# Two feed-forward units per attention head in place of three, and eighteen between the chunk loop and the first head in place of twelve

### What does this kernel compute?

```python
x = x + conv_mixer(group_norm(x))          # projection, depthwise 3x3 conv, silu, chunked scan, norm, gate, projection
t = to_tokens(x)                           # per image 1024 tokens x 192
t = t + attention(layer_norm(t))           # 6 causal heads of 32
n = layer_norm(t)
probs = softmax(n @ gate_w + gate_b)       # 4 experts, the best 2 kept and renormalised
h = gelu(einsum("bsd,edh->ebsh", n, w1) + b1)     # hidden size 768
y = einsum("ebsh,ehd->ebsd", h, w2) + b2
t = t + einsum("bse,ebsd->bsd", gates, y)
```

### What does the change do?

Six units move from the heads to the stretch between the chunk loop and the first head: each head has two units, and units 12 to 29 stand ahead of the first head. The places of the output additions and the gate rows follow: `add_outputs` of block 2 comes before the statistics of `x1`, that of block 3 before the maxima of the first head, that of block 4 behind them, and in the heads there are two (heads 2 and 5) in place of three (heads 1, 3 and 5). The work itself is the same.

```diff
-PER_HEAD = HT // 2
-FIRST_HEAD = 4 * HT
+PER_HEAD = HT // 3
+FIRST_HEAD = 5 * HT
...
 VectorE
+                if experts:
+                    add_outputs(it, 2)
                 row_stats(x1, "x1")
...
                 split_low("split1", qkv_in)
-                if experts:
-                    add_outputs(it, 2)
...
                     stack(0, j)
+                if experts:
+                    add_outputs(it, 3)
                 maxima(0)
                 if experts:
-                    add_outputs(it, 3)
+                    add_outputs(it, 4)
...
-                    if experts and h % 2 == 1:
-                        add_outputs(it, 4 + h // 2)
+                    if experts and h % 3 == 2:
+                        add_outputs(it, 5 + h // 3)
...
 GpSimd
-                    low_halves(it, range(2 * HT, 3 * HT + 1))
-                    pool.wait_ge(S["h_lo_ready"], prev(it, "h_lo_ready", 3 * HT + 1))
+                    low_halves(it, range(2 * HT, 20))
+                    pool.wait_ge(S["h_lo_ready"], prev(it, "h_lo_ready", 20))
...
 ScalarE
-                gelus(12)
+                gelus(12, 13)
                 for c in range(CH):
                     out_of(("yt", c), y_tok[:, c, :], bank(("yt", c))[:, 0:D_INNER])
                 root(0)
-                gelus(13, 14)
+                gelus(14, 15)
...
-                    gelus(15 + n)
+                    gelus(16 + n)
+                if experts:
+                    gate_row(it, 2)
                 for c in range(CH):
                     out_of(("x1", c), x1[:, c, :], bank(("x1", c))[:, 0:C_MODEL])
-                    if c == CPH - 1 and experts:
-                        gelu(it, 17)
-                        gate_row(it, 2)
+                    if c in (3, 5):
+                        gelus(18 + c // 5)
                 root(1)
-                gelus(18)
+                gelus(20)
                 split_high("split1", qkv_in)
-                gelus(19)
+                gelus(21)
...
-                gelus(20)
+                gelus(22, 23)
+                if experts:
+                    gate_row(it, 3)
                 for c in range(CH):
                     out_of(("v", c), v_tok[:, c, :], bank(("v", c))[:, 0:C_MODEL])
                     if c == CPH - 1:
-                        gelus(21)
-                gelus(22, 23)
+                        gelus(24)
+                gelus(25, 26, 27, 28, 29)
                 if experts:
-                    gate_row(it, 3)
+                    gate_row(it, 4)
...
-                    if experts and h % 2 == 1:
-                        gate_row(it, 4 + h // 2)
+                    if experts and h % 3 == 2:
+                        gate_row(it, 5 + h // 3)
...
 TensorE
-                piece(ups=[12])
+                piece(ups=[12, 13])
...
-                piece(ups=[13, 14], downs=[12])
+                piece(ups=[14, 15], downs=[12, 13])
...
-                    piece(ups=[15 + n], downs=[13 + n])
+                    piece(ups=[16 + n], downs=[14 + n], row=(None, 2)[n])
...
-                    if c == CPH - 1:
-                        piece(ups=[17], downs=[15], row=2)
-
-                piece(downs=[16, 17])
-                piece(ups=[18])
+                    if c == 1:
+                        piece(downs=[16])
+                    if c == 3:
+                        piece(ups=[18], downs=[17])
+                    if c == 5:
+                        piece(ups=[19])
+
+                piece(ups=[20], downs=[18])
+                piece(ups=[21], downs=[19])
                 split("split1", t1n, "t1n_ready")
-                piece(ups=[19])
+                piece(ups=[22], downs=[20])
...
-                piece(ups=[20], downs=[18])
+                piece(ups=[23], downs=[21], row=3)
...
                     if c == CPH - 1:
-                        piece(ups=[21], downs=[19])
-                piece(ups=[22], downs=[20])
+                        piece(ups=[24], downs=[22])
+                piece(ups=[25], downs=[23])
...
                 for k in range(len(PIECES)):
-                    if k == 4:
-                        piece(ups=[23], downs=[21], row=3)
+                    if k % 2 == 0 and 2 <= k <= 8:
+                        piece(ups=[25 + k // 2], downs=[23 + k // 2], row=4 if k == 8 else None)
                     unshifted(0, k)
-                piece(downs=[22, 23])
+                piece(downs=[28, 29])
...
-                    a, b, c3 = of_head(h)
+                    a, b = of_head(h)
                     piece(ups=[a])
...
-                    piece(ups=[b], downs=[a])
-                    piece(ups=[c3], row=4 + h // 2 if h % 2 == 1 else None)
+                    piece(ups=[b], downs=[a], row=5 + h // 3 if h % 3 == 2 else None)
...
                         if p == 0:
-                            piece(downs=[b, c3])
+                            piece(downs=[b])
```

More of the change, by code:

```diff
@@ L947, in front @@
                 if experts:
-                    low_halves(it, range(3 * HT + 1, UNITS))
+                    low_halves(it, range(20, UNITS))
             front(0, False)
@@ L1420, in unshifted @@
                             pe.wait_ge(S["h_hi_ready"], prev(it, "h_hi_ready", FIRST_HEAD + h * PER_HEAD))
-                            pe.wait_ge(S["g_ready"], prev(it, "g_ready", 4 + h // 2))
+                            pe.wait_ge(S["g_ready"], prev(it, "g_ready", 5 + h // 3))
                     diagonal = c0 <= t * P < c0 + n
```

### What did one profiled run look like?

One profiled execution on the slowest core, in us unless ns is written; L12 is line 12 of the kernel. 1 busy time (PEld: TensorE's weight loads), 2 busy tenths in 40 slices (PEclk: granted clock), 3 DMA queues, 4 the chain that ended last, 5 costly groups with the idle time before them and its releaser, 6 DMA issues.

```text
span 6774.0 us, 104961 instructions
## 1 busy us (share of the span) xinstructions
PE 5885.6 (87%) x33712; PEld 4055.5 (60%) x33712; DVE 4239.1 (63%) x8201; ACT 3529.3 (52%) x6210; POOL 1581.9 (23%) x1252
## 2 busy tenths in 40 slices
PE   4888989889898988988889898898989989899899
PEld 3556556666566656566665665655656565666656
DVE  6556576665766657676665756657566576665752
ACT  2335555545555555545555455555555555555554
POOL 1013131221312213132231312313122131221314
PEclk9769989999898999989989898998989999899999
DMA  1000000000000000000000000000000000000000
GB/s 55 5 8 8 9 8 3 11 8 9 8 3 11 8 11 6 3 11 8 11 6 11 4 8 11 8 9 8 3 11 8 11 6 3 11 8 11 6 3 8
DMA packets 24078, 61.24 MB, mean 9 GB/s; under 512 B 5074, under 2 KB 5972, under 8 KB 23508
## 3 DMA queue, kind: packets, MB, share of 16 engines
q1 hardware_dynamic: 23508, 54.02, 2.8%
HBM read 41.42 MB, written 12.58 MB: 8 GB/s over the span
## 4 chain that ended last, share of the span: by engine, by line
PE 61%; DVE 18%; issue 9%; ACT 8%; DMA 1%; POOL 1%; ACTq 0%; DVEq 0%; SPq 0%; POOLq 0%
PE h_ps L1188 10%; PE front_ps L1188 8%; PE front_ps L1452 6%; DVE xs L673 6%; PE front_ps L1263 4%; PE front_ps L1436 4%; PE h_ps L1423 3%; PE front_ps L1465 3%; PE front_ps L1341 2%; PE front_ps L1382 2%; PE front_ps L1344 2%; PE y_ps L1221 2%; PE y_ps L1225 2%; PE y_ps L1226 2%; PE y_ps L1222 2%
## 5 line engine op out<-in xcount | busy, mean ns | idle before, releaser
L895 POOL TENSOR_TENSOR h_lo<-h_raw,h_hi 128x512 fp32r<-128x512 f32 x768 | 1086.1, 1419 | 4134.7 <-ACT h_hi L975 4134.5
L1188 PE MATMUL h_ps<-ffn_in,w 128*128 128x512 f32 x3840 | 1077.1, 414 | 87.7 <-ACT h_hi L975 51.2
L974 ACT ACTIVATE h_raw<-h_ps,b 128x512 f32<-128x512 f32 x768 | 528.9, 689 | 934.4 <-PE y_ps L1226 621.1
L1188 PEld LDWEIGHTS h_ps<-ffn_in,w 128*128 128x128 f32 x3840 | 722.1, 197 | 287.5 <-ACT h_hi L975 79.7
L994 ACT ACTIVATE probs<-front_ps 128x512 f32<-128x512 f32 (+3 forms) x1152 | 505.8, 489 | 558.1 <-PE front_ps L1439 371.5
L782 DVE TENSOR_REDUCE mx<-h_ps 128x1 f32<-128x512 f32 (+1 forms) x960 | 493.8, 553 | 410.3 <-PE h_ps L1423 261.5
L673 DVE SCALAR_TENSOR_TENSOR xs<-x_pad,conv_w,xs 128x1024 f32<-128x1024 f32 (+1 forms) x512 | 726.0, 1418 | 18.2
L975 ACT ACTIVATE h_hi<-h_ps,b 128x512 fp32r<-128x512 f32 x768 | 524.6, 683 | 0.0
L1452 PE MATMUL front_ps<-probs,v_tok 128*32 128x512 f32 (+3 forms) x2304 | 503.6, 516 | 0.0
L1452 PE MATMUL front_ps<-probs,ones 128*32 128x512 f32 (+3 forms) x2304 | 503.6, 516 | 0.0
L1436 PEld LDWEIGHTS front_ps<-q_t,k_t 98*128 98x128 f32 x1152 | 217.9, 198 | 414.2 <-ACT probs L994 256.8
(11 more groups left out here) (245 smaller groups left out, 11988.0 us busy)
## 6 DMA issues: line engine op xcount, KB each, us to landing
x_raw<-x_dram SPq DMA_DIRECT2D x16, 512.0 KB, 3.9
x_raw<-x_dram SPq DMA_DIRECT2D x32, 256.0 KB, 5.1
x_res<-x_dram SPq DMA_DIRECT2D x16, 512.0 KB, 4.0
out_dram<-acc SPq DMA_DIRECT2D x32, 256.0 KB, 2.0
group_mean<-group_mean_dram SPq DMA_DIRECT2D x16, 256.0 KB, 5.3
x_res<-x_dram SPq DMA_DIRECT2D x16, 256.0 KB, 4.5
out_dram<-acc SPq DMA_DIRECT2D x32, 128.0 KB, 2.3
w_raw<-w_dram SPq DMA_DIRECT2D x4, 768.0 KB, 4.6
```

The source lines that it names most:

```text
L895: p.tensor_tensor(h_lo[:, u % 2, :], h_raw[:, u % 2, :], h_hi[:, u % 2, :].bitcast(F32), ALU.subtract).then_inc(S["h_lo_ready"], 1)
L974: s.activation(h_raw[:, u % 2, :], up_ps(u), ACT.Gelu, bias=b1[:, col:col + 1])
L1188: last = mm(dst, l, r, start=start and i == 0, stop=stop and i == 4)
```

### What were the times without the change?

| | |
|---|---|
| time, median of 3 runs | 6767.56 us (6765.16 to 6772.22) |
| the profiled execution: its own time, its span | 6775.78 us, 6774.0 us |
| TensorE busy | 5885.6 us, 87% |
| VectorE busy | 4239.1 us, 63% |
| ScalarE busy | 3529.3 us, 52% |
| GpSimd busy | 1581.9 us, 23% |
| chain that ended last | TensorE 61%, VectorE 18%, issue 9%, ScalarE 8% |
| one up-projection matmul, 3840 of them (line 1188, `h_ps`) | 414 ns mean |
| activations of a unit on ScalarE (lines 974 and 975) | 689 ns and 683 ns mean |
| subtraction of a unit on GpSimd (line 895) | 1419 ns mean |

### What was expected?

VectorE's stacking was taken to bound the heads, while TensorE was nearly full ahead of them. 7.8 us back against 11.2 us added gave net 3.4 us longer in each of 15 images, 51 us: 6819 us, range 6745 to 6880.

### Faster or slower?

The kernel now needs 3.2% more time.

The changed kernel takes 6992.19 us (median of 4 runs, 6984.76 to 6993.33) against 6769.89 us of the kernel before on the same chip: ratio 1.0324, 95% interval 1.0311 to 1.0337. That is 222 us, or 14.8 us for each of the 15 images with the feed-forward layer beside them. The forecast was 6819 us, with a range of 6745 to 6880 us: the direction was right, the size was not.

A forecast was written before the change was run, and what follows sets the result against it.

The forecast's parts named there:

- The bound of the heads: Heads: the chain of waits runs through VectorE's stacking of the next head's queries and keys, though TensorE is busy 25 us of 26 to 27.
- What the third unit cost that chain: Heads: GpSimd's subtraction stretches a VectorE cast from 0.42 to 1.41 us; 1.0 us back in each of five stacking heads.
- The heads as a whole: All heads: 7.8 us back per image, from 5.0 us in five heads, 0.8 us for an addition and 2.0 us.
- an addition less: One of two 27.0 us heads with an output addition becomes a 26.2 us one: 0.8 us back.
- in the last: Last head, which has no stacking: about 2.0 us back.
- The stretch ahead of the heads: Between chunk loop and first head, TensorE busy 66.7 of 77.2 us: six units come in and cost 11.2 us.
- Ahead of the y transposes: One unit before the y transposes costs 1.4 us, its two activations delaying the copies.
- from the y norm over the output projection to the split: Units beside the output projection cost 1.7 us, as some fall into idle time.
- queries, keys and values: The additional down projection before queries and keys costs 1.2 us.
- the scores: Three whole units beside the first head's scores, where TensorE hardly idles, cost 6.9 us.
- The rival of the prediction: TensorE's own work sets the heads; each gives back 2.35 us, 14.1 and 0.8 against 11.2: 6712 us; chance of faster 0.23.

### Why was the prediction right in direction and wrong in size?

Main cause of the measured outcome, 222 us or 14.8 us an image: six units' matmuls were put where TensorE was already nearly full, and cost 12.9 us an image there; and the heads that they left gave nothing back but took 2.6 us more, because TensorE, waiting for VectorE with less to do, fell to the lower level of its clock. With that wait filled by six matmuls in each of five heads, whose result nobody reads, the changed kernel took 6831.9 us in place of 6992.2: the clock in the heads is 160 us of the loss. The forecast was 3.4 us an image; of the 11.4 us that it fell short, 10.4 are the heads and 1.7 the stretch ahead of them, less 0.7 elsewhere.

**The bound of the heads: right.** The prediction said that VectorE's stacking of the next head's queries and keys sets a head, not TensorE's work. Where the clock stayed full, the heads show that TensorE's work does not: with 1.6 us of matmuls a head taken out of the kernel before, heads of 26.2 and 27.0 us kept their lengths to the tenth, and the chain of waits ran through the stack.

**What the third unit cost that chain: right.** The prediction gave 1.0 us for a VectorE cast stretched by GpSimd's subtraction. The cast went from 1.42 to 0.43 us, the end of the stack from 14.6 to 13.6 us after the head's start. The Trainium skill, SBUF — State Buffer, section "Who interferes with whom", states that VectorE and GpSimd share a pair of ports under an exclusive lock, whose loser waits. The trace agrees with that rule: a cast took 1.41 us beside a subtraction and 0.42 us otherwise.

**The heads as a whole: the step that failed.** The prediction counted 7.8 us back in the heads at an unchanged clock: 1.0 us in each of five heads, 0.8 us for an addition less, 2.0 us in the last. At a full clock this was nearly right: with the wait filled, the heads took 8.8 us less than before, 1.9 of them in the last. The additional 1.0 us is head 0, which in the kernel before ran below the full clock in 10 of the 15 images (25.7 us on the mean, 24.6 us at the full clock). But in the changed kernel the heads took 2.6 us more. The prediction had written down that VectorE, not TensorE, sets the heads, and that TensorE loses a unit in each; it did not draw the conclusion that TensorE would then stand idle, and left the clock as it was without a reason. TensorE waited for the stacked keys 6.4 us in the heads of an image in place of 0.9, and the clock fell. In the image whose rows were read, the clock was 0.82 in head 0, 0.88 in head 2, 0.94 in heads 3 and 4, which makes 23 us at the lower level, 1.2 GHz in place of 2.4 (twice 0.18 of 28.0, 0.12 of 28.3, 0.06 of 26.7 and of 26.8 us); there a matmul with 512 columns took 1.06 us in place of 0.62. Before the change the five heads had clocks of 0.93, 1.00, 1.00, 1.00 and 1.00. The Trainium skill, TensorE: Matmul & The Clock Gate, section "What's actually happening", has it that "the default state is throttled, and activity releases the throttle". The runs agree in both directions: matmuls added into the wait brought heads 0 to 4 to 1.00 and 160 us back, matmuls taken out of the heads of the kernel before made it 87 us slower.

**The stretch ahead of the heads: right in kind, 1.7 us too small.** 11.2 us were forecast, 12.9 came. Ahead of the y transposes 1.2 (forecast 1.4); from the y norm over the output projection to the split 3.1 (1.7); queries, keys and values 0.7 (1.2); the scores 7.85 (6.9, where three units at the forecast's own 2.35 us make 7.05). The term that was mis-sized is that of the output projection: the forecast had part of its units fall into idle time, of which only the split gave any, 2.3 us. Against that, the output projection itself grew by 2.5 us, and the time from the transposes of the normed y to it by 2.8 us (10.2 to 13.1), at a clock of 0.89 in place of 0.99. In the scores, 1.4 us are a new wait: the first down projection of block 4 must wait for VectorE's addition of block 3, which the change placed just ahead of the first head's maxima. How much of the 12.9 us TensorE's work alone would give back stays open: with the wait in the heads filled, and 4.8 us of matmuls left out of the three units beside the scores, the scores became only 1.7 us shorter, as this wait grew to 2.3 us and the clock fell behind it.

**The rival of the prediction,** that TensorE's own work sets the heads and each gives back a whole unit, 6712 us, is refuted by the same heads that kept 26.2 and 27.0 us with 1.6 us less of TensorE's work.

With the clock in the heads held, the kernel comes within 13 us of the forecast, 6831.9 us against 6819 us. Part of that is luck: there the heads give 1.0 us an image more than forecast, which offsets a part of the 1.7 us that the stretch ahead costs more.

### What carries over to other kernels?

When a unit of work is taken from TensorE in a stretch that another engine sets, ask where TensorE will then wait, and look at the granted clock there, before counting the work as harmless or as a gain: here a head whose wait of 1.4 us was left empty took 28.0 us, and 23.6 us with the wait filled. Beside a chain on VectorE, work on TensorE that seems to be free can be what holds the clock; moving it to a stretch in which TensorE is busy throughout pays for it twice. A profile whose busy time grows with an unchanged number of instructions, and whose matmuls of one shape show two durations, says so at once.

### What did the runs show of the hardware?

Fewer matmuls can make a kernel slower, and more can make it faster: 630 fewer in the heads of the kernel before cost 87 us, 450 more in the heads of the changed kernel gained 160 us. The waits behind which the clock fell were short: in head 0 of the changed kernel 0.2 us for ScalarE, 0.4 us for GpSimd and 1.44 us for VectorE within 5 us, after which about 10 us ran at the lower level. Nor does every such wait bring a fall: head 1 of the same image has a wait of 1.45 us at the same place, and a clock of 1.00. So the length of one wait does not tell it, and the heads of different images took different lengths for the same work (head 0 of the changed kernel: 23.6 us at a clock of 1.00, 25.2 at 0.93, 28.3 at 0.82, 31.5 at 0.70).
